# Two of four expert weight tables cast to bf16 in device memory, and a bias row added by TensorE

## What was changed

Tables `wct2` and `wct3` (all eight experts) are cast to bf16 into two internal device tensors, by two DMAs issued early in the GpSimd queue, ahead of the base matrix; the gathers of those pieces read from there. The gather of `convb` moves ahead of the convolution gathers. The bias row is split into two bf16 rows and added to row 64 of M by four matmuls with a selector row; VectorE evicts the second half of M, and ScalarE the first. The third held tile moves ahead of h, and two half tiles' additions move behind the expert's index on VectorE, one half tile before them too.

```diff
+    wcb = [nc.dram_tensor(f"wcb{i}", [E * 128, 2 * D], BF16, kind="Internal").ap()
+           for i in range(2)]
...
             held(0, 1)
-            t.wait_ge(st_ad, 10)
-            held(1, 0)
-            held(1, 1)
+            for i, oh, n_st in ((1, 0, 9), (1, 1, 10), (2, 0, 11), (2, 1, 12)):
+                t.wait_ge(st_ad, n_st)
+                held(i, oh)
             t.wait_ge(d_wd, 16)
...
-            t.wait_ge(st_ad, 12)
-            held(2, 0)
-            held(2, 1)
...
-            mm.then_inc(m_mm, 1)
+                    if kc == 0:
+                        if oh == 0:
+                            t.wait_ge(v_cb, 3)
+                        for part in (W3_CB, W3_MSEL):
+                            t.matmul(pb[6 + oh][0:65, 0:512], w3[64:65, W3_SEL:W3_SEL + 65],
+                                     w3[64:65, part + oh * 512:part + oh * 512 + 512],
+                                     start=False, stop=False)
+                    if kc == C - 1:
+                        mm.then_inc(m_mm, 1)
...
             a.wait_ge(m_mm, 1)
-            a.activation(w3[0:64, W3_MSEL:W3_MSEL + 512], pb[6][0:64, 0:512], AF.Identity,
-                         bias=0.0, scale=1.0)
-            a.activation(w3[0:64, W3_MSEL + 512:W3_MSEL + 1024], pb[7][0:64, 0:512],
-                         AF.Identity, bias=0.0, scale=1.0).then_inc(m_ev, 1)
+            a.activation(w3[0:65, W3_MSEL:W3_MSEL + 512], pb[6][0:65, 0:512], AF.Identity,
+                         bias=0.0, scale=1.0).then_inc(m_ev, 1)
...
             half_aside(8, 2)
-            half_aside(9, 3)
             v.wait_ge(loss_mm, 1)
...
             v.tensor_copy(expidx[:], pick[:, 24:25]).then_inc(v_idx, 1)
+            for i, b in ((9, 3), (10, 4), (11, 5)):
+                half_aside(i, b)
...
-            for i, b in ((10, 4), (11, 5)):
-                half_aside(i, b)
-
+            v.memset(w3[64:65, W3_SEL:W3_SEL + 64], 0.0)
+            v.memset(w3[64:65, W3_SEL + 64:W3_SEL + 65], 1.0)
             v.wait_ge(d_cb, 16)
             v.wait_ge(d_bb, 16)
             v.tensor_add(bb, bb, w3[64:65, W3_CB:W3_CB + 1024]).then_inc(v_cb, 1)
-            v.wait_ge(m_mm, 1)
             v.wait_ge(v_cb, 1)
-            v.tensor_add(w3[64:65, W3_MSEL:W3_MSEL + 512], pb[6][64:65, 0:512],
-                         bb[:, 0:512])
-            v.tensor_add(w3[64:65, W3_MSEL + 512:W3_MSEL + 1024], pb[7][64:65, 0:512],
-                         bb[:, 512:1024]).then_inc(mb_ad, 1)
+            v.tensor_copy(w3[64:65, W3_CB:W3_CB + 1024], bb).then_inc(v_cb, 1)
+            v.wait_ge(v_cb, 2)
+            v.tensor_sub(w3[64:65, W3_MSEL:W3_MSEL + 1024], bb,
+                         w3[64:65, W3_CB:W3_CB + 1024]).then_inc(v_cb, 1)
+            v.wait_ge(m_mm, 2)
+            v.tensor_copy(w3[0:65, W3_MSEL + 512:W3_MSEL + 1024], pb[7][0:65, 0:512]
+                          ).then_inc(m_evv, 1)
...
             g.dma_start(kring[0:1, 0:2048], rows3[0:1, 0:2048]).then_inc(d_rows, 16)
+            for i in range(2):
+                g.dma_start(wcb[i], wct[2 + i]).then_inc(d_wcb[i], 16)
             g.wait_ge(a_mm, 16)
             g.dma_start(w2[:], wbase).then_inc(d_wbase, 16)
...
-            for i in range(4):
-                g.indirect_dma_start(wc[:, i * 2048:(i + 1) * 2048], None, wct[i],
-                                     by_row).then_inc(d_wct[i], 16)
             g.indirect_dma_start(w3[:, W3_CB:W3_CB + 1024], None, convb,
                                  bass.IndirectOffsetOnAxis(ap=expidx[:, 0:1], axis=0)
                                  ).then_inc(d_cb, 16)
+            for i in range(4):
+                if i >= 2:
+                    g.wait_ge(d_wcb[i - 2], 16)
+                g.indirect_dma_start(wc[:, i * 2048:(i + 1) * 2048], None,
+                                     wct[i] if i < 2 else wcb[i - 2], by_row
+                                     ).then_inc(d_wct[i], 16)
```

More of the change, by code:

```diff
@@ L27 @@
 W3_CB = 4104
+W3_SEL = 5128
 W3_BB = 3072
@@ L180, in build_program @@
         d_wd = sem("d_wd")
+        d_wcb = [sem(f"d_wcb{i}") for i in range(2)]
         d_wct = [sem(f"d_wct{i}") for i in range(4)]
@@ L250, in build_program @@
         v_cb = sem("v_cb")
-        mb_ad = sem("mb_ad")
+        m_evv = sem("m_evv")
         st_ad = sem("st_ad")
@@ L565, in _ @@
                     if i == 0 and oh == 0:
+                        t.wait_ge(g_hone, 1)
                         t.wait_ge(m_ev, 1)
-                        t.wait_ge(mb_ad, 1)
-                        t.wait_ge(g_hone, 1)
+                    if i == 0 and oh == 1:
+                        t.wait_ge(m_evv, 1)
                     mm = t.matmul(bank[:, 0:512], w3[0:65, W3_H + lt * 128:W3_H + lt * 128 + 128],
```

## The computation

```python
def ffn(x, base_W, base_b, mu, sigma, down_W, down_b, up_W, up_b, conv_W, conv_b):
    base = x @ base_W.T + base_b
    m1, m2 = x.mean(axis=1), (x * x).mean(axis=1)
    losses = ...                        # (experts, batch), from m1, m2, mu, sigma
    idx = argmin(losses, axis=0)        # one expert for each sequence
    h = relu(x @ down_W[idx] + down_b[idx])          # 1024 -> 64
    a = h @ up_W[idx] + up_b[idx]                    # 64 -> 1024
    y = a @ conv_W[idx].T + conv_b[idx]              # 1024 -> 1024
    return base + y
x = layernorm(x + attn(x))
x = layernorm(x + ffn(x))
```

## The kernel as it stood

| what | value |
|---|---|
| device time, median of 3 runs (lowest to highest) | 397.52 us (396.26 to 397.89) |
| the profiled execution: its own time, and its span on the slowest core | 396.43 us, 394.5 us |
| spans of the 8 cores | 390.2 to 394.5 us |
| TensorE busy | 353.2 us (90% of the span) |
| moved by the GpSimd DMA queue | 21.83 MB, 35.0% of 16 engines' span |
| load of the base matrix: issued at, landed after | 156.88 us, 15.5 us |
| first DMA transpose issued at | 173.82 us |
| loads of the wk pieces in the same queue: median time to landing | 18.4 us |
| eviction of half of M by ScalarE (64x512, L651) | 0.59 us |
| the four convolution gathers: median time to landing | 12.1 us |

### Profiler output for the unedited kernel

How to read it: one execution, slowest core, us unless ns; L and a number is a source line. 1 busy time by engine, 2 the same in 40 slices (tenths; PEclk the granted TensorE clock), 3 DMA queues, 4 the chain that set the end, 5 groups by cost and what they waited for, 6 DMA issues and landing times.

```text
span 394.5 us, 6475 instructions; the slowest of 8 cores (390.2 to 394.5 us)
## 1 busy us (share of the span) xinstructions
PE 353.2 (90%) x1963; PEld 171.6 (43%) x1963; DVE 240.7 (61%) x467; ACT 177.9 (45%) x325; POOL 93.2 (24%) x103
## 2 busy tenths in 40 slices
PE   0499999997999999989999999999799979599990
PEld 0045555553544545534444444444344434134440
DVE  0226777874001323686787798999978940367764
ACT  1025555552111112636676776676553002166755
POOL 8600000000000000137655655556420041000000
PEclk9999999998999999999999999999899999769996
DMA  6999999999900000942136435335222139425454
GB/s 79 157 161 171 166 158 170 181 170 168 173 14 2 1 2 0 156 86 56 40 77 85 56 79 75 63 65 83 55 40 42 27 42 147 79 113 206 163 213 162
DMA packets 43683, 39.24 MB, mean 99 GB/s; under 512 B 35713, under 2 KB 36353, under 8 KB 42754
## 3 DMA queue, kind: packets, MB, share of 16 engines
q0 software_dynamic: 6320, 21.83, 35.0%
q1 hardware_dynamic: 37330, 17.00, 17.9%
HBM read 43.88 MB, written 8.39 MB: 132 GB/s over the span
## 4 chain that ended last, share of the span: by engine, by line
PE 64%; DVE 14%; DMA 7%; issue 6%; POOL 4%; ACT 2%; DVEq 1%; POOLq 0%; ACTq 0%
PE pb L360 15%; PE pb L332 14%; PE pb L482 9%; PE pb L449 7%; PE pb L469 7%; DMA w<-wk 4%; DMA w<-convb,expidx 3%; DVE ekr L821 2%; DVE yt L786 2%; PE pb L346 2%; PE pb L348 2%; PE pb L569 2%; POOL ekr L991 1%; DVE mx L824 1%; PE pb L503 1%
## 5 line engine op out<-in xcount | busy, mean ns | idle before, releaser
L332 PE MATMUL pb<-xt,w 128*128 128x512 bf16 x256 | 64.7, 396 | 16.3 <-DMA xt<-xT 14.2
L482 PE MATMUL pb<-gt,ekr 128*128 128x512 bf16 x256 | 61.4, 383 | 2.3 <-POOL ekr L996 2.3
L449 PE MATMUL pb<-w,xt 128*128 128x512 bf16 x256 | 61.5, 390 | 1.0 <-ACT yt L664 0.7
L469 PE MATMUL pb<-w,xt 128*128 128x512 bf16 x256 | 60.0, 379 | 0.0
L360 PE MATMUL pb<-ekr,xr 128*128 128x512 bf16 x256 | 58.7, 387 | 0.9 <-ACT ekr L588 0.9
L583 ACT ACTIVATE kring<-pb,smallsb 128x512 bf16<-128x512 f32 x32 | 22.0, 687 | 51.5 <-PE pb L332 51.5
L991 POOL TENSOR_TENSOR ekr<-ekr,mx 128x512 f32<-128x512 f32 x32 | 33.3, 1041 | 48.0 <-DVE mx L824 48.0
L332 PEld LDWEIGHTS pb<-xt,w 128*128 128x128 bf16 x256 | 23.9, 100 | 43.0 <-issue 21.9
L449 PEld LDWEIGHTS pb<-w,xt 128*128 128x128 bf16 x256 | 25.3, 100 | 34.5 <-issue 7.2
L482 PEld LDWEIGHTS pb<-gt,ekr 128*128 128x128 bf16 x256 | 25.0, 98 | 32.1 <-issue 3.0
L996 POOL TENSOR_TENSOR ekr<-ekr,kring 128x512 bf16<-128x512 bf16 x32 | 37.0, 1156 | 7.6 <-ACT kring L618 7.6
(11 more groups left out here) (135 smaller groups left out, 442.6 us busy)
## 6 DMA issues: line engine op xcount, KB each, us to landing
out<-yt SPq DMA_DIRECT2D x16, 512.0 KB, 2.6
xr<-xtok POOLq DMA_DIRECT2D x4, 1024.0 KB, 54.4
xt<-xT POOLq DMA_DIRECT2D x3, 1024.0 KB, 34.2
w<-wk POOLq DMA_DIRECT2D x8, 256.0 KB, 18.4
w<-wq POOLq DMA_DIRECT2D x1, 2048.0 KB, 74.1
w<-wv POOLq DMA_DIRECT2D x1, 2048.0 KB, 86.0
w<-wo POOLq DMA_DIRECT2D x1, 2048.0 KB, 97.2
w<-wbase POOLq DMA_DIRECT2D x1, 2048.0 KB, 15.5
```

The source lines that it names most:

```text
L332: mm = t.matmul(pb[i % 2][:, 0:512], w1[:, c * 1024 + kc * 128:c * 1024 + kc * 128 + 128], xt[:, ltb * 4096 + kc * 512:ltb * 4096 + kc * 5 ...
L449: mm = t.matmul(bank[:, 0:512], x2t(lt, kc), w2[:, wb:wb + 512], start=(kc == 0), stop=(alone and kc == C - 1))
L469: mm = t.matmul(pb[n % 2][:, 0:512], x2t(lt, kc), w1[:, wb:wb + 512], start=(kc == 0), stop=(kc == C - 1))
L482: mm = t.matmul(pb[5 + half][:, 0:512], phi(2 * lt + c // 4)[:, (c % 4) * 128:(c % 4) * 128 + 128], gt[:, c * 1024 + half * 512:c * 1024 + ...
```

## Timing with the edit

The changed kernel takes 420.85 us (median of 4 runs, 420.79 to 423.11), against 397.35 us for the kernel before in the same comparison: a ratio of 1.06, 95% interval 1.0571 to 1.0629. It is 23.5 us slower.

A forecast was written before the change was run, and what follows sets the result against it. It took the late gathers to set the end, with a cost in the middle where the casts delay the base matrix into the transposes. The sum was 397.5 - 3.9 + 1.4 = 395.0 us, range 392.3 to 402.5.

The forecast's parts named there:

- How long the casts take: Middle of the kernel: 8.4 MB written at 177 GB/s takes 47 us, ending near 162; base matrix near 177, costing 1.4 us.
- the strongest way to be slower: Device-memory writes slow the cast by a third, ending near 175; base matrix near 189; 402.6 us; slower overall had chance 0.34.
- price of overlap: Attention loop's first steps: 15 us of small transposes sharing DMA engines with large packets lose some 9 us.
- The gain late in the span: From the expert's choice to the first matmul with M: 339.2 for 343.1, a gain of 3.9 us.
- The index: Expert's index on VectorE comes about 0.6 us earlier, since one half tile's addition of 0.66 us leaves its path.
- the second bf16 piece followed the first: Late convolution gathers: two pieces reading half the bytes, formerly 2.6 us apart, save 1.3 us each, 2.6 in all.
- The path behind the last piece: Last piece to first matmul with M: 2.2 us for 4.1, from 1.3 matmul, 0.6 eviction, 0.3 handing over.
- convb's gather ahead of them: Late gathers: moving convb's gather first pushes the convolution pieces back by about 1.2 us.

## Looking back

### Why the prediction was wrong

The forecast was 395.0 us, a gain of 2.5; measured were 420.85 us, a loss of 23.5. The main cause is that the two casts held the GpSimd DMA queue, with the base matrix behind them, until 201.1 us, while the attention loop's first DMA transpose was issued at 171.8 and landed only at 201.7; TensorE waited 28.95 us for it, where it had waited 1.61 us. With the casts alone left out that wait was 1.59 us, and the kernel took 397.92 us.

**How long the casts take: the step that failed.** The prediction divided the 8.4 MB that the casts write by 177 GB/s, the written rate of loads from float32 in device memory to bf16 on chip, added a little, and had them end near 162 us and the base matrix land near 177, 3 us into the transposes, for a cost of 1.4 us. The casts wrote 112 GB/s and ended at 189.6; the base matrix landed at 201.1. The term was mis-sized because it counted only one side. A load that casts reads twice what it writes, and its writing goes on chip; a cast within device memory reads twice and writes once there. In device-memory bytes the three kinds agree: loads 2 x 168 = 336 GB/s, casts 3 x 112 = 336, plain copies (in a run that put them in the casts' place) 2 x 164 = 328. By that sum 8.4 MB of cast is 25.2 MB, 75 us at the loads' 336 GB/s, where the queue had been idle for 48 us. The Trainium skill's page "DMA: Bandwidth & Descriptors", section "Where 436 GB/s comes from", gives about 358 GB/s of device memory for each core and says that it binds for transfers between device memory and on-chip memory. The 328 to 336 GB/s of all three kinds lie a little below it, but it is no ceiling on one core for a short time: a core's gathers from bf16 read 414 GB/s for one us in the changed kernel. Whether the memory or the full DMA engines (share 0.94 to 1.06 in all three kinds) set the limit, no run here separates.

**What an overlap costs.** The collision itself was foreseen, as the strongest way to be slower, with the cast slowed by a third and 402.6 us, just above the stated range. The slower cast nearly came true: 112 GB/s is 37% under 177. But the sum added a third to the time, for an end near 175; a third off the rate makes it 71 us from 110, an end near 181. Its price of overlap was too low as well: 9 us for 15 us. Measured were 27.3 us of added wait for 29.3 us of overlap, nearly all of it, since TensorE has nothing else to do there (it waited 1.6 us for the first transpose before the change too) and a transpose beside a large transfer took 24.7 to 29.9 us instead of 2.4. With the price of the prediction, 29.3 us of overlap would have cost 17.6. With nothing cast and the base matrix merely loaded 18 us later, the kernel took 411.2 us, 12.6 us over the kernel before on its chip. So it is any large transfer, not the cast.

The reason stands in the packets. While the base matrix was loading, from 183 to 195 us, the DMA engines moved 118 packets of the load and 118 of the transposes, one for one. A transpose alone has 544, or 34 for each of 16 engines, and a packet of the load kept an engine busy for 1.5 us (94.2% of 12 us on 16 engines, by 118). By these numbers, an estimate, a transpose beside such a load needs some 50 us, so it ends only when the load does. The Trainium skill's page "DMA: Bandwidth & Descriptors", section "Queues, rings and completion order", says that each engine takes its queues in turn, a whole packet at a time. The trace agrees, with 118 packets to 118; no run here varied the packets' size.

**The gain late in the span.** Predicted were 3.9 us up to the first matmul with M. From the start of the expert's choice to that matmul the trace shows 1.8, and from there to the end another 1.0, which was not forecast and which no run explains. The index came 0.5 us sooner (forecast 0.6). On six of the eight cores the second bf16 piece followed the first by 1.2 to 1.3 us instead of 2.6, on the two others by 1.9 and 2.6 (forecast 1.3). The path behind the last piece shrank to 2.3 us without casts (forecast 2.2), in part by luck: the last matmuls of M took 1.9 us at half clock where 1.3 were forecast, and eviction and handing over only 0.4 beyond them where 0.9 were. But with convb's gather ahead of them the pieces came 2.6 us later, not 1.2: its distance behind the last piece had been read as its length. And most of the last matmuls of M ran at half clock in the changed kernel (4.40 us for 12), so the end of M was set by TensorE there and no longer by a gather.

**The rest of the change.** Without the casts, and with all else of the change kept, but all pieces gathered from float32, the kernel took 397.92 us, ratio 0.9984 (0.996 to 1.0008). With one cast instead of two it took 396.39, ratio 0.9958 (0.9927 to 0.9989): one cast ended before the base matrix was issued, and nothing collided. By that interval it is 0.1 to 0.7% faster than the kernel before. One of the two casts fitted the idle window; the second ran past its end.

### What to carry to other kernels

Before filling an idle stretch of a DMA queue, count the bytes that the new transfer reads from and writes to device memory, and divide by the rate of the loads counted in the same way. Then ask what is queued behind it, and what small, urgent transfer begins where it should have ended, and count that one's packets: here each of them waited for a packet of the large transfer. Past that point each us of overrun cost TensorE 0.9 us with the two casts (27.3 for 29.3) and 0.7 us with the base matrix alone loaded late (12.5 for 17.4).

### What the runs showed that was not expected

- Gathers from bf16 wrote 414 GB/s on chip in their best us (362 to 363, DMA share 1.07), where loads from float32 wrote 168 GB/s at 1.05: in bytes read 414 and 336 GB/s. So it was the float32 source, not the bf16 destination, that had held the written rate down. On four other cores the best us had 303 to 377.
- During the stall, with TensorE idle, its granted clock fell to 0.50 (the 1.2 GHz level), and the first step after it ran at that level, 3.62 us for 1.89.
- In the kernel whose base matrix was loaded late, a DMA transpose landed 8.5 us after its issue, in the middle of the load, since 512 of its packets had moved before the load's first one. The next, issued 1.4 us later, took 17.0 us, until the load's end. On all eight cores of the changed kernel the first transpose took 27.4 to 31.2 us.
